# Moving router work across the last scan, and routing the last groups one at a time

**Trace summary.** The page is one execution under the profiler, slowest core; times in us unless marked ns, Lnnn a source line. Parts: engine busy times, 40 slices in busy tenths (PEclk is TensorE's granted clock), DMA queues, the critical chain, the costliest instruction groups (busy, mean ns, idle before and its releaser), DMA issues.

```text
span 1223.5 us, 17250 instructions
## 1 busy us (share of the span) xinstructions
PE 961.5 (79%) x5996; PEld 731.4 (60%) x5996; DVE 1020.8 (83%) x1317; ACT 915.2 (75%) x1672; POOL 950.8 (78%) x541
## 2 busy tenths in 40 slices
PE   5699999999999999999999977674373577888281
PEld 2266776766766766767767767564272245676281
DVE  7699999999999999999999999987244999864241
ACT  2699999999999999999999998855132467555130
POOL 4399999999999999999999998876754344355553
PEclk9799999999999999999999997785586789988586
DMA  6324334334243323223233234304113000000115
GB/s 184 115 69 133 110 99 133 96 111 138 88 122 96 87 92 97 84 95 95 84 100 90 83 99 129 93 21 183 49 57 87 0 1 1 1 12 25 36 55 152
DMA packets 80726, 104.01 MB, mean 85 GB/s; under 512 B 7321, under 2 KB 45081, under 8 KB 80257
## 3 DMA queue, kind: packets, MB, share of 16 engines
q1 hardware_dynamic: 77568, 96.55, 26.7%
q0 software_dynamic: 3072, 6.36, 1.5%
HBM read 85.49 MB, written 17.40 MB: 84 GB/s over the span
## 4 chain that ended last, share of the span: by engine, by line
DVE 35%; issue 24%; PE 20%; POOL 11%; ACT 7%; DMA 2%; POOLq 0%; DVEq 0%; SPq 0%; ACTq 0%
DVE r L1491 16%; DVE PS L1485 6%; POOL wi L1122 3%; PE PS L752 3%; POOL dispatched L477 3%; PE PS L731 3%; PE PS L467 2%; PE PS L456 2%; ACT work L949 2%; ACT wo L933 2%; PE PS L788 2%; ACT rows_out L659 2%; DVE stats L631 1%; PE PS L1346 1%; DVE work L1600 1%
## 5 line engine op out<-in xcount | busy, mean ns | idle before, releaser
L1122 POOL TENSOR_TENSOR wi<-r,work 128x1024 f32<-128x1024 f32 x256 | 601.9, 2367 | 59.1 <-DVE r L1491 56.5
L1491 DVE TENSOR_TENSOR_SCAN r<-wo,PS 128x1024 f32<-128x1024 f32 x256 | 573.4, 2275 | 6.0 <-PE PS L731 1.6
L752 PEld LDWEIGHTS PS<-ident,wi 128*128 128x128 f32 x2048 | 237.5, 143 | 85.4 <-issue 66.6
L752 PE MATMUL PS<-ident,wi 128*128 128x128 f32 x2048 | 273.5, 278 | 6.2 <-POOL wi L1122 5.1
L949 ACT ACTIVATE work<-work,bT 128x256 f32<-128x256 f32 x528 | 223.8, 496 | 0.9 <-PE PS L731 0.7
L731 PE MATMUL PS<-ident,work 128*128 128x128 f32 x1056 | 146.9, 284 | 44.2 <-DVE r L1491 43.2
L933 ACT ACTIVATE wo<-work,acols 128x510 f32<-128x510 f32 x256 | 169.1, 711 | 4.2 <-DVE r L1491 3.8
L933 ACT ACTIVATE wo<-x,acols 128x510 f32<-128x510 f32 x256 | 167.5, 710 | 4.6 <-DVE x L1464 3.1
L731 PEld LDWEIGHTS PS<-ident,work 128*128 128x128 f32 x1056 | 120.9, 145 | 62.4 <-DVE r L1491 60.9
L788 PE MATMUL PS<-xT,w_misc 128*128 128x512 f32 x256 | 125.9, 609 | 1.9 <-ACT xT L702 1.7
L477 POOL DMA_INDIRECT dispatched<-rows_out,put_at x64 | 63.4, 990 | 36.4 <-DVE rows_out L585 19.5
(11 more groups left out here) (196 smaller groups left out, 1723.7 us busy)
## 6 DMA issues: line engine op xcount, KB each, us to landing
work<-c_rows SPq DMA_DIRECT2D x256, 256.0 KB, 3.2
combined<-slots SPq DMA_DIRECT2D x4, 1024.0 KB, 6.0
r<-combined SPq DMA_DIRECT2D x8, 512.0 KB, 6.0
dispatched<-slots SPq DMA_DIRECT2D x2, 1040.0 KB, 7.2
work<-dispatched SPq DMA_DIRECT2D x8, 260.0 KB, 3.7
x<-x_in SPq DMA_DIRECT2D x4, 512.0 KB, 7.4
x_beta<-wi SPq DMA_DIRECT2D x4, 512.0 KB, 2.9
x<-x_beta SPq DMA_DIRECT2D x4, 512.0 KB, 5.2
```

Source lines behind the costliest of these rows:

```text
L752: last = nc.tensor.matmul(y4[:, i, h, :], hC[:, s % RING, UT * h + P * i:UT * h + P * i + P], ident[:], start=(n == 0 and i % 2 == 0 and h ...
L1122: nc.gpsimd.tensor_tensor(halves_of(hC[:, s % RING]), halves_of(hs[:, s % RING]), Cs[:, s % C_RING, :].rearrange("p (h t) -> p h t", h=1). ...
L1491: nc.vector.tensor_tensor_scan(hs[:, s % RING, way], dA[:, s % RING, way], flat(X[s % 2])[:, way], 0.0, ALU.mult, ALU.add).then_inc(sem("m ...
```

**Old kernel.**

| | before |
|---|---|
| median of 3 runs | 1223.32 us |
| profiled execution, own time | 1225.55 us |
| its span | 1223.5 us |
| busy: PE, DVE, ACT, POOL | 79%, 83%, 75%, 78% |
| chain that ended last: DVE, issue, PE, POOL, ACT, DMA | 35%, 24%, 20%, 11%, 7%, 2% |
| put (L477), 64 of them | 63.4 us busy, 990 ns each |

**Task.**

```python
x = x + mamba_both_ways(layernorm(x))          # its result is normalised: ln_gamma * (...) + ln_beta
x = x + ffn(layernorm(x))                      # first router, f = 0
x = x + rwkv(layernorm(x))                     # time mix (WKV scan), then channel mix (relu squared)
x = x + ffn(layernorm(x))                      # second router, f = 1

def ffn(inputs):                               # E = 8 experts, CAPACITY 256
    tokens = layer_norm(inputs) 
    logits = tokens @ gate_weight.T
    probs = softmax(logits)
    top1 = argmax(logits)
    onehot = one_hot(top1, E)
    rank_e = cumsum(onehot, axis=0) - onehot   # tokens before this one that chose the same expert
    rank = sum(rank_e * onehot, -1)
    keep = rank < CAPACITY
    weight = probs[top1] * keep
    dispatch[top1, rank if keep else 0] += tokens * keep
    h = gelu(einsum("ech,ehi->eci", dispatch, wi))
    expert_out = einsum("eci,eih->ech", h, wo)
    return tokens_in + weight * expert_out[top1, slot]
```

**Change tried.** The first norms of quarters 1 and 2 ("n1": statistics, power, shift, apply, gamma) go into the last two scan units; before, quarter 1's was spread up to the end of the last unit and beyond, and quarter 2's came after it. `place(0)` goes from between the last two scans to behind the last. `place` is reordered so that less follows the counts, and has fewer operations. In the second router the quarters 2 and 3 become four single groups, with logits, choice, counts and placing each; the puts follow them. In the slots from 10 on, the shift of "e1" comes one slot earlier and the apply of "n4" goes between the second and third ReLU.

```diff
+ROUTED = ([(2 * q, 2) for q in range(QUARTERS)], [(0, 2), (2, 2), (4, 1), (5, 1), (6, 1), (7, 1)])
+LOGITS = [first + n - 1 + TOKENS for first, n in ROUTED[1]]
+LATE = 3
+PUTS = {10: (0,), 11: (1,), 12: (2,), 13: (3, 4), 14: (5,), 15: (6,), 16: (7,)}
...
+        def batch(f, b):
+            first, n = ROUTED[f][b]
+            return slice(TG * first, TG * (first + n))
...
         def act_route(act):
 
             act_norm(act, "e0", x, 1, 1, 0)
-            act_norm(act, "n1", yo, 2, 0, 0)
             act_tokens(act, 0, 2)
             act_tokens(act, 0, 3)
+            act_norm(act, "e0", x, 2, 1, 0)
             act_norm(act, "n1", yo, 3, 0, 0)
-            act_norm(act, "e0", x, 2, 1, 0)
             act_probs(act, 0, 1)
...
         def pe_route(pe):
             for q in range(1, QUARTERS):
                 pe_tokens(pe, 0, 2 * q)
                 pe_tokens(pe, 0, 2 * q + 1)
+                if q > 1:
+                    pe_counts(pe, 0, q - 1)
                 pe_logits(pe, 0, q)
-                pe_counts(pe, 0, q)
+            pe_counts(pe, 0, QUARTERS - 1)
...
-            pool_gamma(pool, 1)
             puts(0, 0)
             pool_rstd(pool, "e0", 1, 1)
-            pool_rstd(pool, "n1", 2, 0)
             puts(0, 1)
             puts(0, 2)
-            pool_gamma(pool, 2)
+            pool_rstd(pool, "e0", 2, 1)
             pool_rstd(pool, "n1", 3, 0)
             puts(0, 3)
-            pool_rstd(pool, "e0", 2, 1)
             pool_gamma(pool, 3)
-            for k in range(4):
-                puts(1, k)
-                if k == 0:
-                    pool_rstd(pool, "e0", 3, 1)
+            puts(1, 0)
+            puts(1, 1)
+            pool_rstd(pool, "e0", 3, 1)
+            puts(1, 2)
+            puts(1, 3)
...
             def place(q):
...
+                nc.vector.scalar_tensor_tensor(out=away, in0=first, scalar=-float(CAP), in1=token[:, qs], op0=ALU.mult,
+                                               op1=ALU.subtract)
+                dve.wait_ge(sem(f"e{f}_prob"), q + 1)
+                nc.vector.tensor_reduce(den, cut(rtf[2 + q % 2]), AX.X, ALU.add).then_inc(sem(f"e{f}_den"), 1)
+                dve.wait_ge(sem(f"e{f}_den"), q + 1)
+                link(nc.vector.reciprocal(weight, den))
                 if (f, q) == (0, 0):
                     dve.wait_ge(sem("m_g"), task_number("cnt", 0, 0) + 1)
                 else:
                     dve.wait_ge(sem(f"e{f}_counts"), q + 1 if f else q)
-                link(nc.vector.tensor_tensor(rtf[5], count_bank(f, q), onehot[:, qs, :], ALU.mult))
-                link(nc.vector.tensor_reduce(rank, rtf[5], AX.X, ALU.add))
-                nc.vector.tensor_scalar(keep, rank, float(CAP), None, ALU.is_lt)
-                link(nc.vector.scalar_tensor_tensor(out=t1, in0=first, scalar=-float(CAP), in1=rank, op0=ALU.mult,
-                                                    op1=ALU.add))
-                link(nc.vector.tensor_tensor(t2, t1, token[:, qs], ALU.subtract))
-                link(nc.vector.tensor_tensor(t3, t2, keep, ALU.mult))
-                link(nc.vector.tensor_tensor(t4, t3, own[:, qs], ALU.add))
-                nc.vector.tensor_copy(put_at[:, qs], t4)
-                dve.wait_ge(sem(f"e{f}_prob"), q + 1)
-                nc.vector.tensor_reduce(t5, rtf[2 + q % 2], AX.X, ALU.add).then_inc(sem(f"e{f}_den"), 1)
-                dve.wait_ge(sem(f"e{f}_den"), q + 1)
-                link(nc.vector.reciprocal(mx, t5))
-                nc.vector.tensor_tensor(rows_out[:, qs, D + 1], mx, keep, ALU.mult).then_inc(sem(f"e{f}_index"), 1)
+                link(nc.vector.tensor_tensor(cut(rtf[5]), count_bank(f, q), onehot[:, qs, :], ALU.mult))
+                link(nc.vector.tensor_reduce(rank, cut(rtf[5]), AX.X, ALU.add))
+                nc.vector.scalar_tensor_tensor(out=rows_out[:, qs, D + 1], in0=rank, scalar=float(CAP), in1=weight,
+                                               op0=ALU.is_lt, op1=ALU.mult)
+                link(nc.vector.tensor_tensor(there, away, rank, ALU.add))
+                link(nc.vector.scalar_tensor_tensor(out=there, in0=rank, scalar=float(CAP), in1=there, op0=ALU.is_lt,
+                                                    op1=ALU.mult))
+                link(nc.vector.tensor_tensor(there, there, own[:, qs], ALU.add))
+                nc.vector.tensor_copy(put_at[:, qs], there).then_inc(sem(f"e{f}_index"), 1)
...
                     if u == UNITS - 2 and k == 12:
                         dve_shift_of(dve, "n1", 0, 0)
+                        output_stats(1)
+                    if u == UNITS - 2 and k == 15:
+                        dve_shift_of(dve, "n1", 1, 0)
                     if u == UNITS - 1:
                         if k == 1:
                             dve_route_in(dve, link, 0)
+                        if k == 3:
+                            output_stats(2)
                         if k == 5:
                             dve_shift_of(dve, "e0", 0, 1)
-                        if k == 10:
-                            output_stats(1)
+                        if k == 7:
+                            dve_shift_of(dve, "n1", 2, 0)
                         if k == 12:
                             choose(0)
-                        if k == 13:
-                            dve_shift_of(dve, "n1", 1, 0)
-                        if k == 14:
-                            place(0)
-
+
+            place(0)
             dve_route_in(dve, link, 1)
-            output_stats(2)
...
             dve_shift_of(dve, "e0", 1, 1)
-            dve_shift_of(dve, "n1", 2, 0)
+            dve_route_in(dve, link, 2)
             dve_bank(dve, ("out", UNITS - 1, 0))
             output_stats(3)
-            dve_route_in(dve, link, 2)
+            dve_shift_of(dve, "e0", 2, 1)
             dve_shift_of(dve, "n1", 3, 0)
-            dve_shift_of(dve, "e0", 2, 1)
             choose(1)
+            place(1)
             dve_route_in(dve, link, 3)
-            place(1)
...
+                    if u == UNITS - 2 and k == 13:
+                        pool_rstd(pool, "n1", 1, 0)
+                    if u == UNITS - 1 and k == 4:
+                        pool_rstd(pool, "n1", 2, 0)
+                    if u == UNITS - 1 and k == 6:
+                        pool_gamma(pool, 1)
+                    if u == UNITS - 1 and k == 14:
+                        pool_gamma(pool, 2)
-                    if u == UNITS - 1 and k == 11:
-                        pool_rstd(pool, "n1", 1, 0)
...
-                    if u == UNITS - 1 and k == 15:
-                        act_norm(act, "n1", yo, 1, 0, 0)
+                    if u == UNITS - 1 and k in (1, 2):
+                        act_norm(act, "n1", yo, 1, 0, k - 1, 2)
+                    if u == UNITS - 1 and k in (11, 12):
+                        act_norm(act, "n1", yo, 2, 0, k - 11, 2)
+                if i - 1 in LOGITS[:LATE]:
+                    act_probs(act, 1, LOGITS.index(i - 1))
                 if i >= TAIL:
                     if in_slot(i, TOKENS):
                         act_apply(act, "e1", x, i - TOKENS, 1)
-                    if in_slot(i, APPLY4):
-                        act_apply(act, "n4", r, i - APPLY4, 0)
                 if in_slot(i, HIDDEN):
...
                     for j in range(FT):
+                        if j == 2 and i >= TAIL and in_slot(i, APPLY4):
+                            act_apply(act, "n4", r, i - APPLY4, 0)
                         act.wait_ge(sem("b_fk"), FT * g + j + 1)
...
-                if i >= LOGITS and (i - LOGITS) % 2 == 0:
-                    act_probs(act, 1, (i - LOGITS) // 2)
+                if i - 1 in LOGITS[LATE:]:
+                    act_probs(act, 1, LOGITS.index(i - 1))
...
-                if i >= PLACE and (i - PLACE) % 2 == 0:
-                    pe_counts(pe, 1, (i - PLACE) // 2)
+                if i == LOGITS[-1]:
+                    pe_logits(pe, 1, len(LOGITS) - 1)
+                if i - 1 in LOGITS:
+                    pe_counts(pe, 1, LOGITS.index(i - 1))
                 if in_slot(i, HIDDEN):
                     value(i)
-                if i >= LOGITS and (i - LOGITS) % 2 == 0:
-                    pe_logits(pe, 1, (i - LOGITS) // 2)
+                if i in LOGITS[:-1]:
+                    pe_logits(pe, 1, LOGITS.index(i))
...
-                if in_slot(i, TOKENS):
+                if in_slot(i, TOKENS) and i <= TAIL:
                     dve_shift(dve, "e1", i - TOKENS, 1)
...
-                if i >= LOGITS and (i - LOGITS) % 2 == 0:
-                    choose((i - LOGITS) // 2)
-                if i >= PLACE and (i - PLACE) % 2 == 0:
-                    place((i - PLACE) // 2)
+                if in_slot(i, ADD) and i >= TAIL:
+                    dve_shift(dve, "e1", i - ADD, 1)
+                if i - 1 in LOGITS[LATE:]:
+                    choose(LOGITS.index(i - 1))
+                if i - 1 in LOGITS:
+                    place(LOGITS.index(i - 1))
+                if i in LOGITS[:LATE]:
```

(92 more changed lines are left out.)

**Outcome.** Run time went down by 0.69%.

The changed kernel takes 1214.33 us (median of 15 runs, 1210.29 to 1222.34) against 1224.55 us of the kernel before (15 runs, 1220.76 to 1229.09). The ratio is 0.9931, with a 95% interval of 0.9911 to 0.9951: faster by 0.69%, or 8.4 us (1224.55 x 0.0069). The medians alone lie 10.2 us apart; the means, 1224.70 and 1216.22 us, lie 8.5 apart, because six of the 15 runs took 1218.68 to 1222.34 us and nine 1210.29 to 1216.08. Forecast were 1207 us and a gain of 16. The profiled execution took 1220.09 us, one of the longer ones of its kernel, with a span of 1218.1 us.

A forecast was written before the change was run, and what follows sets the result against it. Two stretches were taken to bound the kernel: GpSimd's 32 puts behind the last scan, and the second router with the norms ahead of the first ReLU. 1223.3 - 9 - 4 - 4 = 1206 us; predicted 1207, range 1200 to 1214.

The forecast's parts named there:

- Second router, foreseen 8 us: Second router: 4 us from putting groups 4 to 6 earlier, another 4 us from cutting the norms ahead of the first ReLU.
- cut of the norms ahead of the first ReLU: Normalising run of 2.79 us ahead of the first ReLU: its n4 half goes in three slots, some 1.4 us each, 4 us.
- Four puts stay behind the last placing instead of eight: Second router's end: going one by one saves 5.0 us, plus about 0.8 from shorter placing, minus about 2 for rounds: 4 us.
- First router, foreseen 9 us: GpSimd's puts behind the last scan: second quarter's indices about 12 us earlier, GpSimd then waits about 3 us; net 9 us.
- The last scan ends about when it did: Last scan units: one more set of statistics, 2.5 to 4 us, in return for first quarter's placing (4.1 us) moved behind.
- Indices 12 us earlier: First router: followed engine by engine, the second quarter's indices come about 12 us earlier.
- GpSimd waits about 3 us for the third quarter: First router: third quarter's indices come late, its counts standing behind the next transposes on TensorE; GpSimd waits about 3 us.
- counter-case: Last two units' work delays GpSimd's last product 4 us; slots 12 to 16 stretch 2 us each, puts not shortened: 1227 us.

**Why the prediction was too high in its gain.**

Foreseen was faster, and it is faster; foreseen were 16 us, measured are 8.4 by the ratio 0.9931 (the medians, 1224.55 and 1214.33 us, lie 10.2 apart). The main cause of the measured gain is the second router's part: with it, the shorter placing, and the order around the last scans as before, the kernel took 1214.84 us against 1224.1 us, ratio 0.9923 (0.9902 to 0.9944), as much as the whole change.

- **Second router, foreseen 8 us: right in size.** From the first router's last put to the second's it took 272.6 us before, 264.1 and 262.0 us in two profiles after. The cut of the norms ahead of the first ReLU, priced at 4 us, goes with a last group that is ready earlier: the last add of the RWKV block lies 245.2 us behind the first router's last put before and 240.1 us after (5.1 us). How much of that is the moved n4 norms was not run by itself: the earlier shifts and exponentials of these slots are in it too.
- **"Four puts stay behind the last placing instead of eight": the wrong reason for about the right size, foreseen 4 us.** Eight puts still run without a gap at the end. They start at 1146.67, right behind the placing of group 6, and the last group's placing, over by 1150.12, finds GpSimd still busy with them. What is saved is that group 6 no longer waits for the logits of group 7: from the last add to the indices that release these eight puts it took 17.4 us before (1134.00 to 1151.36) and 13.9 us after (1132.50 to 1146.40), 3.5 us.
- **First router, foreseen 9 us: this step failed.** From the same point in the last unit but one to the first router's last put it took 146.7 us before and 144.0 and 143.4 us after, some 3 us. With this part and the shorter placing, but the second router as before, it was 142.9 us, and the kernel took 1218.79 us, ratio 0.9965 (0.9936 to 0.9994). The kernel with the old order and the shorter placing already took 144.7 us there, about 0.8 of its 2 us by the placing and the rest by one operation on 128x8 elements that was stretched less (0.53 instead of 1.82 us); so the new order itself brought 0.7 to 1.8 us. The 9 us were 12 for earlier indices, less 3 for a wait, with nothing for the scan units; the wait came as foreseen, the other two terms were off:
  - "The last scan ends about when it did": the scan units took 77.9 us before and 80.1 and 79.1 after, and 76.1 with the old order and the shorter placing. The exchange of work was priced rightly: the third quarter's statistics cost 3.0 us in the units, and the shorter placing that left them had taken 3.3. Two things were not in the sum. The second quarter's statistics used to stand in the last unit where TensorE has the output product, the transposes of tokens and the logits to do; without them the scans came first and VectorE waited for TensorE, 0.36 and 1.09 us. All six profiles with the new order have these waits (the first with 2.24 in place of 0.36, at a granted clock of 0.50 in the 4 us from 804.39), and neither profile with the old order lists a wait there. And the one-hot of the first quarter took 2.02 instead of 0.22 us and ended within 0.1 us of a GpSimd multiplication, in all six too. That it was the moved statistics that had hidden TensorE's work is read from the order of the rows; no run puts them back alone.
  - "Indices 12 us earlier": the second quarter's puts start 37.0 us behind the last scan before and 28.4 to 28.6 us after, 8.5 us. The missing 3.5 us stand in the trace as one wait. The second quarter's placing now comes straight behind its choice and reads the exponential first, and VectorE waits 3.50 or 3.51 us for it in all six profiles with the new order, since on ScalarE it stands behind two runs of norms of 3.2 us each. Before, it stood behind two such runs as well, but VectorE had an add and statistics of 3.8 us between choice and placing, and read it without a wait. What a kernel with the exponential ahead of these norms would gain was not run, and the counts of this quarter, done on TensorE at 853.28 us in the first profile, would have to come earlier with it. Two other causes were run. GpSimd's late product isn't one: the third quarter's multiplication with gamma, which was to leave the stretch, still ran at 828.87 us, just behind the last scan, but with the product 2.2 us earlier the indices came at the same time. Contention in the first quarter's placing isn't enough: this placing took 5.4 us, in which two small operations took 1.22 and 2.19 us and ended with GpSimd's operations at 831.04 and 833.36. Put behind the next add and statistics, it took 1.9 us, but the puts came 1.9 us later still, with the wait of 3.50 us unchanged.
  - "GpSimd waits about 3 us for the third quarter": it waited 3.29 us, and with the counts straight behind the logits 0.71 us. That was right in cause and size. In all the 24 last puts took 35.5 us, where before they took 31.8.
- **What the counter-case got right:** the way named as strongest to a slower kernel had the added work delay GpSimd's last product by 4 us. In the first profile the product ends 10.9 us later by the clock (822.48 to 833.36), of which 6.2 lie ahead of the change: 4.6 us. But its second half, slots of the second router stretched by 2 us each, did not come.
- **The range** of 1200 to 1214 us was too narrow by 0.33 us for the median, and runs of the changed kernel alone spread over 12 us (1210.29 to 1222.34). In one profile of it VectorE stood still for 4.9 us ahead of anything changed, while TensorE ran at the lower clock; in another of the same kernel it didn't. Whether the change makes such stalls likelier is open: no run isolates it.

The Trainium skill, page "SBUF — State Buffer", section "Who interferes with whom", says that VectorE and GpSimd share a port pair under an exclusive lock, that a VectorE instruction with two SBUF inputs contends with a GpSimd instruction that reads SBUF, and that the issue order decides who blocks. The trace agrees: VectorE's operations of 1.22 and 2.19 us have two SBUF inputs each, began after GpSimd's (829.85 behind 828.87, 831.18 behind 831.01) and ended within 0.03 us of them; in the third quarter's placing, where GpSimd had no such operation, the same two took 0.17 us each.

**What to carry to other kernels.**

When work moves out of a serial stretch into a loop, price the loop's other engines too, not only the work. Here 3.0 us of statistics went into the last scan units and 3.3 us of placing left them, and yet the units took 2.7 to 4.0 us longer than with the old order and the same placing: the scans ran into TensorE's work (1.5 us of waits at the two scans, 3.3 in the execution with the low clock), and one small operation was stretched by 1.8 us beside a GpSimd multiplication. When a step is brought forward, follow each of its inputs: the second quarter's placing came early enough to wait 3.5 us for an exponential on ScalarE that nobody had waited for before. When an engine issues a fixed series (32 puts, 1.26 us each), ask which index releases the last run of puts without a gap: it was group 6's, not the last one's. And let an operation that waits for little (the counts) stand ahead of one that waits for much (the next transposes), or a gap opens on an engine that had none (3.29 against 0.71 us).

**What was not expected of the hardware.**

- The same program ran 724 to 730 us at a granted clock of 0.50 in one execution and at 1.00 in another, with 20 and 47 matmuls in the window. In the window ahead of it, 718 to 724 us, both were at 0.73 and 0.72, with TensorE busy for 4.4 us of 6 in the first and 5.3 in the second.
- Contention moves rather than goes away: with placing out of the way, the stall of 2 us showed up on a `tensor_scalar` of 8 elements a partition (1.97 us), and GpSimd's multiplication took 3.16 instead of 2.17 us.
